# Slice sums as one-pass products of split rows and split slice weights, one step later

## The diff under test

- Blocks 0 to 13: the four fp32 products of a block become twelve fp32r products (`rowL` with `swH`, `rowH` with `swL`, `rowH` with `swH`, for each of four row tiles). They run in the step after, two tiles in slot 1 and two in slot 6, where the fp32 ones ran in slots 27, 28 and 31. Block 13's fall in the tail. Blocks 14 and 15 keep fp32 products in the tail.
- GpSimd rounds `x1n` (slot 9), subtracts to get `rowL`, and rounds half a block of `sw` at a time into `swH` (slots 28 and 31). VectorE makes `swL` (slot 31, and slot 4 of the next step). The one `swH`/`swL` pair is reused for both halves, behind the semaphore `s_sl` of the slice products.
- ScalarE's second exp of the logits moves from slot 27 to 28, and with it VectorE's sum and GpSimd's weights from 29 to 30. The store of `sw` is issued in slot 4 of the next step.
- Several semaphores of the tail are merged into three, and the tile `heads` moves.

```diff
-EXPS = (22, 27)
-SUMS = (24, 29)
-WEIGHTS = (24, 29)
+EXPS = (22, 28)
+SUMS = (24, 30)
+WEIGHTS = (24, 30)
 SLICES = (27, 28, 31, 31)
+ROWS_SPLIT = 9
+ROUNDS = (28, 31)
+LOWER = (31, 4)
+SPLIT_SLICES = (1, 6)
...
+            def split_rows(e):
+
+                wait_pool(s_x1n, e + 1)
+                wait_pool(s_sl, PAIR * e + 1)
+                pool.tensor_copy(rowH[:, :, :], x1n[:, :, :]).then_inc(s_rw, 1)
+                wait_pool(s_rw, 2 * e + 1)
+                pool.tensor_tensor(rowL[:, :, :], x1n[:, :, :], rowH[:, :, :].bitcast(F32), ALU.subtract).then_inc(s_rw, 1)
+
+            def round_weights(e, a):
+
+                wait_pool(s_sw, TA * e + PAIR * a + PAIR)
+                wait_pool(s_sl, PAIR * e + a + 1)
+                pool.tensor_copy(swH[:, :, :], sw[:, PAIR * a:PAIR * a + PAIR, :]).then_inc(s_swH, 1)
...
                     for n in range(NG):
                         second(s - 2, n)
                         first(s - 1, n)
+                        if n == NAT and behind > 2:
+                            store_sw(s - 3)
                         evacuate(s, n)
-                    store_sw(s - 2)
...
+            def split_slices(e, p):
+
+                pe.wait_ge(s_rw, 2 * e + 2)
+                pe.wait_ge(s_swL, PAIR * e + p + 1)
+                for i in range(PAIR):
+                    a = PAIR * p + i
+                    mm(pST[:, :], rowL[:, a, :], swH[:, i, :], start=False, stop=False)
+                    mm(pST[:, :], rowH[:, a, :], swL[:, i, :], start=False, stop=False)
+                    last = mm(pST[:, :], rowH[:, a, :], swH[:, i, :], start=False, stop=False)
+                last.then_inc(s_sl, 1)
...
+                        if behind > 2 and n in SPLIT_SLICES:
+                            split_slices(s - 3, SPLIT_SLICES.index(n))
...
+                def lower_weights(self, a):
+                    dve.wait_ge(s_swH, PAIR * self.e + a + 1)
+                    tts(swL[:, :, :], sw[:, PAIR * a:PAIR * a + PAIR, :], swH[:, :, :].bitcast(F32), ALU.subtract)\
+                        .then_inc(s_swL, 1)
```

More of the change, by code:

```diff
@@ L156, in gnn_ffn @@
         xin = sb("xin", [P, TA, D])
+        over = ExitStack()
+        rowH = sb("rowH", [P, TA, D], F32R, over)
+        over.close()
         hp = sb("hp", [P, TA, D])
@@ L213, in gnn_ffn @@
         gs.close()
+        split = ExitStack()
+        sb("below_split", [P, 16384], F32, split)
+        swH = sb("swH", [P, PAIR, H * G], F32R, split)
+        swL = sb("swL", [P, PAIR, H * G], F32R, split)
+        rowL = sb("rowL", [P, TA, D], F32R, split)
+        split.close()
         top = ExitStack()
-        sb("below_top", [P, 18552], F32, top)
+        sb("below_top", [P, 18944], F32, top)
         fc = sb("fc", [P, DI], F32, top)
-        heads = sb("heads", [P, DI], F32, top)
         cw = sb("cw", [P, 6, 3], F32, top)
@@ L289, in gnn_ffn @@
         fcx = ab(G)
-        yT = z6(KC)
-        yq = z6(KC)
+        heads = ab(DI)
+        yT = heads[:, 0:KC * G].rearrange("p (a b) -> p a b", a=KC)
+        yq = heads[:, KC * G:DI].rearrange("p (a b) -> p a b", a=KC)
         rms = ab(G)
@@ L377, in gnn_ffn @@
         s_bn = sem("x1_statistics_ready")
-        s_fk = sem("sinh_factor_kept")
         s_is = sem("isolated_rows_ready")
@@ L408, in gnn_ffn @@
         s_st = sem("st_product")
+        s_rw = sem("x1n_rows_split")
+        s_swH = sem("swH_ready")
+        s_swL = sem("swL_ready")
+        s_sl = sem("split_slices_done")
         s_zero = sem("zeroes_made")
@@ L447, in gnn_ffn @@
         s_gw = sem("V_scaled")
[L448 to L455, removed]
+        s_lp = sem("last_block_halves_by_tensor")
+        s_la = sem("last_block_halves_by_act")
+        s_ld = sem("last_block_halves_by_dve")
+        LP_AGGREGATE, LP_TURNED = (1, 2), 3
+        LA_EXP, LA_HIGH = (1, 2), 3
+        LD_SCALES, LD_ELU, LD_X1N, LD_LOW = (1, 2), 3, 4, 5
         chl = sem("dve_last_chain")
@@ L713, in keep_factor, with slice_weights @@
                 pool.tensor_copy(dst, c4[:, R_F, :]).then_inc(s_pl, 1)
-            def slice_weights(e, a):
+            def split_rows(e):
[8 more added lines that the diff above has]
+                pool.tensor_copy(swH[:, :, :], sw[:, PAIR * a:PAIR * a + PAIR, :]).then_inc(s_swH, 1)
+            def slice_weights(e, a, general=False):
                 sw = slice_buffer(e)
@@ L719, in slice_weights @@
                     wait_pool(s_swo, 16 * e)
-                    wait_pool(s_st, e)
+                    if general:
+                        wait_pool(s_st, e)
+                    else:
+                        wait_pool(s_swL, PAIR * e)
                 wait_pool(s_rs, PAIR * e + a + 1)
@@ L731, in first, with second @@
                     sigmoid_roots(e)
-            def second(e, n):
+            def second(e, n, general=False):
                 if n == 3:
@@ L737, in second @@
                     keep_factor(e)
+                if n == ROWS_SPLIT and not general:
+                    split_rows(e)
                 if n in WEIGHTS:
-                    slice_weights(e, WEIGHTS.index(n))
+                    slice_weights(e, WEIGHTS.index(n), general)
+                if n in ROUNDS and not general:
+                    round_weights(e, ROUNDS.index(n))
             def prepare_mixer():
@@ L797, in _ @@
                     first(0, n)
-                with pool.Fori(1, NSB - 1) as e:
+                with pool.Fori(1, NSB - 2) as e:
                     for n in range(NG):
@@ L802, in _ @@
                 d, e = NSB - 2, NSB - 1
+                for n in range(ROUNDS[1]):
+                    first(d, n)
+                    second(d - 1, n)
                 deviation(d)
                 keep_factor(d)
+                round_weights(d - 1, 1)
                 prepare_bias()
@@ L822, in _ @@
                     for n in range(NG):
-                        second(e, n)
+                        second(e, n, True)
                 prepare_mixer()
@@ L982, in _, with stream @@
                     evacuate(1, n)
-                with act.Fori(2, NSB) as s:
+                def stream(s, behind):
                     for n in range(NG):
@@ L987, in _ @@
                         first(s - 1, n)
+                        if n == NAT and behind > 2:
+                            store_sw(s - 3)
                         evacuate(s, n)
-                    store_sw(s - 2)
+                stream(2, 2)
+                with act.Fori(3, NSB) as s:
+                    stream(s, 3)
                 d, e = NSB - 2, NSB - 1
@@ L997, in _ @@
                 copy_acc(e, False)
+                load_x(e)
                 store_x1(d)
-                load_x(e)
+                store_sw(d - 1)
                 act.wait_ge(s_x1, e)
                 for h in range(2):
-                    act.wait_ge(s_rd2, h + 1)
+                    act.wait_ge(s_ld, LD_SCALES[h])
                     for i in range(PAIR):
@@ L1006, in _ @@
                                               scale=c4[:, R_RS, a:a + 1])
-                    last.then_inc(s_ex2, 1)
+                    last.then_inc(s_la, 1)
                 copy_x1nH(d)
                 for h in range(2):
-                    act.wait_ge(*((s_y, NSB) if h else (s_y2, 1)))
+                    act.wait_ge(*((s_y, NSB) if h else (s_ld, LD_ELU)))
                     for a in range(PAIR * h, PAIR * h + PAIR):
@@ L1024, in _ @@
                 copies(2)
-                act.wait_ge(s_xT2, 1)
-                act.activation(x1nH[:, 0:PAIR * P], half_bank(0), ACT.Copy).then_inc(s_xH2, 1)
+                act.wait_ge(s_lp, LP_TURNED)
+                act.activation(x1nH[:, 0:PAIR * P], half_bank(0), ACT.Copy).then_inc(s_la, 1)
                 act.wait_ge(s_x1T, NSB)
@@ L1225, in logits @@
                 if isinstance(e, int) and e == NSB - 1 and a == 0:
-                    pe.wait_ge(s_xL2, 1)
+                    pe.wait_ge(s_ld, LD_LOW)
                 else:
@@ L1264, in zero_slices @@
                 pe.wait_ge(s_wc, 1)
-                mm(pST[:, :], zeros[:, :], WcH[:, :].bitcast(F32), start=True, stop=False)
+                mm(pST[:, :], zeros[:, :], WcH[:, :].bitcast(F32), start=True, stop=False).then_inc(s_sl, 1)
             def slices(e, a):
@@ L1276, in slices @@
                 if a == TA - 1:
-                    last.then_inc(s_st, 2 if closes else 1)
+                    last.then_inc(s_st, NSB if closes else 1)
+            def split_slices(e, p):
[7 more added lines that the diff above has]
+                last.then_inc(s_sl, 1)
             def first(e, n):
@@ L1281, in first, with second @@
                     aggregate(e)
-            def second(e, n, sums):
+            def second(e, n, sums, general=False):
                 if n == 9:
@@ L1287, in second @@
                     logits(e, LOGITS.index(n), sums)
-                for a in range(TA):
-                    if n == SLICES[a]:
-                        slices(e, a)
+                if general:
```

(60 more changed lines are left out.)

## The program it belongs to

```python
x = x + gnn(layernorm(x), adj)                      # attention over the 8192x8192 mask
xn = layernorm(x)
fx = (xn @ W_fx.T + b_fx)                           # heads split off: (H, N, P)
sw = softmax((xm @ W_slice.T + b_slice) / temp)     # (H, N, G), xm = xn @ W_x.T + b_x
st = einsum('bhnc,bhng->bhgc', fx, sw) / (sw.sum(2) + 1e-05)   # slice sums over all N rows
ot = hydra(st)
out = einsum('bhgc,bhng->bhnc', ot, sw)
return x + out @ out_w.T + out_b
```

## Where the time went without the edit

| what | value |
|---|---|
| median of 3 runs | 954.44 us (953.39 to 954.45) |
| the profiled execution: time, span | 955.22 us, 953.4 us |
| granted TensorE clock, mean | 0.976 |
| busy: TensorE, VectorE, ScalarE, GpSimd | 901.0, 703.3, 695.7, 205.4 us |
| fp32 slice products into `pST` | 59.4 us busy, 120 instructions (two for each product) |
| GpSimd's `sw` multiply, 128x1024 | 2643 ns each, 29 times |
| adj loads, 2 MB each | 128, 13.2 us median to landing |
| step s = 9 in the trace | 565.16 to 611.59 us |

### Profiler output for the unedited kernel

How to read it: one execution, slowest core, us unless ns; L and a number is a source line. 1 busy time by engine, 2 the same in 40 slices (tenths; PEclk the granted TensorE clock), 3 DMA queues, 4 the chain that set the end, 5 groups by cost and what they waited for, 6 DMA issues and landing times.

```text
span 953.4 us, 18553 instructions
## 1 busy us (share of the span) xinstructions
PE 901.0 (95%) x5953; PEld 704.1 (74%) x5953; DVE 703.3 (74%) x1444; ACT 695.7 (73%) x1157; POOL 205.4 (22%) x152
## 2 busy tenths in 40 slices
PE   6759999999999999999999999999999999799998
PEld 6637677777777777777777777776767676578998
DVE  5989466787787878787878786969696966865434
ACT  4348588878787878787888888888888887543430
POOL 0063001122222222231313131313131313400000
PEclk9769999999999999999999999999999999799999
DMA  6958999999999999999999999999999986045862
GB/s 200 356 200 339 399 378 397 386 380 408 383 408 384 401 389 392 399 394 398 393 397 396 395 392 398 385 407 380 413 378 413 381 343 229 12 180 215 295 198 89
DMA packets 92744, 326.04 MB, mean 342 GB/s; under 512 B 7816, under 2 KB 13320, under 8 KB 88864
## 3 DMA queue, kind: packets, MB, share of 16 engines
q1 hardware_dynamic: 85936, 301.41, 82.5%
q10 hardware_dynamic: 6768, 24.12, 6.3%
HBM read 301.39 MB, written 24.12 MB: 341 GB/s over the span
## 4 chain that ended last, share of the span: by engine, by line
PE 69%; DVE 20%; issue 6%; ACT 3%; DMA 1%; POOL 1%; ACTq 0%; DVEq 0%; SPq 0%
PE acc L1107 39%; PE pair L1107 12%; PE tp L1190 9%; PE pST L1107 5%; DVE mask L1590 4%; DVE r L1825 3%; PE tp L1504 2%; DVE lg L1827 2%; ACT adjT L958 2%; DVE r L1834 2%; DVE vst L1549 1%; PE tp L1258 1%; DVE xst L1543 1%; DMA xs<-in_x_dram 1%; PE pair L1221 1%
## 5 line engine op out<-in xcount | busy, mean ns | idle before, releaser
L958 ACT ACTIVATE adjT<-tp 128x1024 fp32r<-128x1024 uint8 x512 | 493.6, 1034 | 82.1 <-PE acc L1107 53.9
L1107 PE MATMUL acc<-adjT,ghi 128*128 128x512 f32 x1024 | 432.7, 423 | 14.1 <-ACT adjT L958 10.4
L1107 PE MATMUL acc<-adjT,glo 128*128 128x512 f32 x1024 | 403.2, 394 | 0.0
L1590 DVE TENSOR_SCALAR mask<-adj 128x2048 uint8<-128x2048 int32 x256 | 337.2, 1327 | 59.2 <-PE tp L1190 55.9
L1107 PEld LDWEIGHTS acc<-adjT,ghi 128*128 128x128 f32 x1024 | 193.7, 189 | 64.7 <-ACT adjT L958 23.0
L1107 PEld LDWEIGHTS acc<-adjT,glo 128*128 128x128 f32 x1024 | 194.2, 190 | 35.9 <-issue 3.6
L1190 PEld LDWEIGHTS tp<-identb,mask 128*128 128x128 bf16 x2048 | 118.0, 99 | 74.9 <-issue 62.4
L1190 PE MATMUL tp<-identb,mask 128*128 128x128 bf16 x2048 | 160.5, 222 | 2.1 <-DVE flag L1680 2.1
L723 POOL TENSOR_TENSOR sw<-es,r 128x1024 f32<-128x1024 f32 x29 | 76.6, 2643 | 170.8 <-DVE r L1836 170.8
L695 POOL TENSOR_TENSOR c<-c,expo 128x8 f32<-128x8 f32 x16 | 26.3, 1641 | 267.2 <-ACT c L876 262.9
L1825 DVE TENSOR_REDUCE r<-pair 128x16 f32<-128x1024 f32 x28 | 34.2, 1220 | 48.9 <-PE pair L1107 48.9
(11 more groups left out here) (365 smaller groups left out, 997.8 us busy)
## 6 DMA issues: line engine op xcount, KB each, us to landing
adj<-in_adj_dram SPq DMA_DIRECT2D x128, 2048.0 KB, 13.2
slice_weights_scratch<-sw ACTq DMA_DIRECT2D x15, 1024.0 KB, 9.4
swl<-slice_weights_scratch SPq DMA_DIRECT2D x10, 1024.0 KB, 5.3
inT<-slice_weights_scratch SPq DMA_DIRECT2D x5, 1024.0 KB, 7.6
xs<-in_x_dram SPq DMA_DIRECT2D x16, 256.0 KB, 6.7
xin<-in_x_dram ACTq DMA_DIRECT2D x16, 256.0 KB, 7.0
x_scratch<-x ACTq DMA_DIRECT2D x16, 256.0 KB, 6.4
out_dram<-lg SPq DMA_DIRECT2D x16, 256.0 KB, 2.1
```

Source lines behind the costliest of these rows:

```text
L958: act.activation(adjT[:, n % NAT, :], tp8[m % NTP][:, n % GPM, :], ACT.Copy, bias=-FLOOR)\
L1107: return pe.matmul(out_ap, lhsT, rhs, start=start, stop=stop)
L1590: ts(mask[:, h % NMB, :, :], adjb[q % NBUF].rearrange("p (a h j) -> p a h j", a=TA, h=MPQ)[:, :, h % MPQ, :], 0, FLOOR, ALU.is_gt, ALU.add ...
```

## On the chip

The edit cost 0.87% of the run time.

The kernel after takes 961.28 us (median of 4 runs) against 954.45 us before (4 runs), a ratio of 1.0087 with a 95% interval of 1.0065 to 1.011. It is slower by 6.8 us, under 1%; 937.5 us had been forecast. The profiled execution has a span of 958.8 us against 953.4 us.

A forecast was written before the change was run, and what follows sets the result against it. TensorE was taken to bound the steps, 45.8 of 46.4 us busy. Gains of 11.5 - 1 + 8 = 18.5 us, less 1.5 us for transfers, gave 937.5 us, range 932 to 946.

The forecast's parts named there:

- The price of the products: TensorE's slice products: two fp32 take 1.72 us, six fp32r 1.41 us; a block's products fall from 3.44 to 2.82 us.
- The step that failed: TensorE in the steps: 11.5 us less product work and 8 us less waiting were taken to shorten the kernel directly.
- The later exp: ScalarE's second exp, one slot later: slot 27's `adjT` tile no longer waits behind it, saving 0.6 us in 14 steps, 8 us.
- VectorE's room: VectorE in a step: two 128x1024 subtractions, about 2.5 us, fit into 6.3 us in which it waits for TensorE.
- The tight point: Second half: slot 1's products, GpSimd's rounding (2.64 us), then VectorE's subtraction, due by slot 6 with some 2 us to spare.
- The tail was charged 1 us: Block 13's products go into the tail, mostly where TensorE waits for VectorE anyway; 1 us was charged.
- The transfers: Transfers busy all the time at 395 GB/s; a 45.2 us step needs 406, so 1.5 us of gain was taken off.
- The strongest way to end slower: Slot 6: slow GpSimd rounding makes TensorE wait about 1.4 us a step, giving about 958 us; slower had chance 0.04.

## Afterwards

### Why the prediction was wrong

The main cause of the outcome is that the change moved TensorE work away from the place where it hid a wait. The new products do cost TensorE less, 45.13 us busy in a step instead of 45.80, but the step grew from 46.43 to 46.57 us, so some 18 us of expected gain came to nothing. What then made the kernel slower was outside the steps: 2.9 us in the tail, and 5.3 us in mixer and output, of which 4.7 us went when the code alone was moved.

- **The price of the products was right.** Six fp32r products take 1.40 and 1.46 us in the chain after, where 1.41 was assumed, against 1.72 us for two fp32 products.
- **The step that failed: less work on TensorE and one wait less make the step that much shorter.** The forecast added 11.5 us of cheaper products and 8 us of a wait that would go, and gave the products' new place no price. Before, 3.44 us of products stood in slots 27 to 31 of a step's 32, between ScalarE's late second exp and its copy of `acc`, and gave ScalarE the time to catch up. In slots 1 and 6 of the next step they come after that copy. TensorE now waits 1.4 us for it in every step. With the products moved and left in fp32, the exp and the store as late as in the kernel after, and no added work on VectorE or GpSimd, a step took 47.24 us and the kernel 964.06 us. With ScalarE's copy one evacuation earlier in the kernel after, the wait fell to 0.5 us, the step to 46.20 us and the kernel to 955.35 us.
- **The later exp was judged right in kind, not in worth.** Moving ScalarE's second exp from slot 27 to 28 was to end a 0.6 us wait for a late `adjT` tile in each step, 8 us in all. That wait is gone. But the exp was part of a loop (logits, VectorE 12.5 us, ScalarE 8.3 us, TensorE 25.7 us, sum 46.5), and the next member took over. With the exp back in slot 27 the loop was one evacuation longer: 47.5 us a step, 969.41 us in all, against 958.71 us for the same code with the exp in slot 28.
- **VectorE's room was overrated.** Its two subtractions were priced at 2.5 us a step. They take 2.92 and 1.23 us, and VectorE is busy 41.63 us instead of 36.65. The long one starts at 613.04 us, inside GpSimd's multiply of `sw` (612.22 to 614.87), and ends 1.1 us after it, at 615.96. The Trainium skill, page "GPSIMD Engine Reference", section "Specifications", says that GpSimd shares its SBUF interfaces with VectorE, with contention for instructions of VectorE that have two SBUF inputs, as these have. The trace agrees by those numbers; no run moved the two apart. The added work was hidden while the copy was late. With the copy earlier it cost 0.5 us a step: cutting the subtractions to 32 numbers a partition gave 45.67 us instead of 46.20. The tight point named in the prediction, slot 6, was the right place, but VectorE and not GpSimd's rounding (1.13 us, priced at 2.64) came late there.
- **The tail was charged 1 us and lost 2.9.** VectorE comes late there: the four layernorm operations that make `x1n` began 3.7 us into the tail instead of 2.7, and took 2.67 us beside GpSimd's work instead of 1.11. TensorE stood idle for them for 3.2 us instead of 1.3, and behind that the granted clock was 0.50 for some 3.4 us. The tail took 42.1 us instead of 43.7 in two runs in which the clock stayed at 1.00 at that place: with the copy earlier and the subtractions cut, and with the subtractions whole and the exp back in slot 27. So 1.6 us of the 2.9 went both without and with the subtractions, each time together with the half clock; their own share was not separated, nor how the other 1.3 us divide.
- **The mixer's start was not in the prediction at all, and cost most of 5.3 us.** The new schedule lengthens TensorE's code, chiefly by writing one step out by itself ahead of the loop, and every later instruction moves. TensorE now stops 2.42 us soon after its jump to the mixer, and then runs at a granted clock of 0.50. Adding only never-executed instructions took the stop out of the kernel after (958.71 us; mixer and output 111.1 us instead of 115.8) and put one of 3.61 us into the kernel before (958.97 us against 954.82). The Trainium skill, page "Runtime: NRT & Kernel Launch", section "Instruction fetch mechanics", says that code is fetched in 16 KiB blocks of 256 instructions, and that a taken branch breaks the sequential prefetch: where its target lies outside the current window, the target's page has to be fetched before execution goes on. The runs agree in that the stop comes and goes with the place of the code. They differ in where it stands: 8 transposes and 9 matmuls behind the jump, in each of the three runs that have it (2.42, 2.98 and 3.61 us). That it is a fetch is inferred.
- **The transfers were no limit down to 45.67 us a step.** They were named as a possible loss at 406 GB/s, which a step of 45.2 us would need. With the copy earlier and the subtractions cut, a step of 45.67 us ran with 401 GB/s and no wait for a load; a shorter one was not reached.
- **The strongest way to end slower** was named as slot 6, through GpSimd, at about 958 us. That the kernel ended near there is no merit of it: in the steps the wait was for the copy of `acc`, which the prediction did not look at, since before the change the copy was done 0.1 us before TensorE needed it, and the loss itself came from tail and mixer.

### What to carry to other kernels

Before work is moved or made cheaper on the busiest engine, look at which waits of that engine it covers: follow the slowest other engine from its late point to the next place where the busy engine needs it, and add up the loop. Busy time saved counts only down to the longest such loop, and here the second (VectorE, 0.5 us) lay just under the first. When a change adds straight-line code, look for idle time with no releaser behind later jumps, and test it with instructions that never run.

### What the runs showed of the hardware that was not expected

- The place of TensorE's code behind a jump was worth 4 to 5 us: 954.82 against 958.97 us in the kernel before, with the same instructions executed. Half of it or more is the stop (2.4 to 3.6 us). Behind it the granted clock is 0.50, and 23 matmuls took 1.55 us, where all 32 of the group took 1.08 us at 1.00.
- TensorE's idle time in the tail cost more than itself. In the kernel after, 3.2 us without work were followed by some 3.4 us at a granted clock of 0.50, in which eight transposes took 1.71 us instead of 0.87. After 2.3, 1.4 and 1.3 us without work at the same place in other runs the clock was 1.00.
- A VectorE subtraction of two 128x1024 SBUF tiles took 2.92 us when it began within GpSimd's multiply, and 1.23 us when it began 0.2 us ahead of a small GpSimd power. That power took 2.17 us there and 1.01 us in the tail, but the subtraction is not shown to be the reason: in the kernel before, beside two mask instructions of VectorE and no subtraction, it took 2.38 us. GpSimd's cast of the same size took 1.13 us, less than half of its two-input multiply (2.67 us).
